# One matmul of 128 columns in place of two of 64 for half of each column-form tile, and a small VectorE operation moved

**Profile.** The page is one execution under the profiler, slowest core; times in us unless marked ns, Lnnn a source line. Parts: engine busy times, 40 slices in busy tenths (PEclk is TensorE's granted clock), DMA queues, the critical chain, the costliest instruction groups (busy, mean ns, idle before and its releaser), DMA issues.

```text
span 149.6 us, 4421 instructions
## 1 busy us (share of the span) xinstructions
PE 121.7 (81%) x1876; PEld 105.6 (71%) x1876; DVE 103.0 (69%) x211; ACT 38.6 (26%) x129; POOL 38.5 (26%) x56
## 2 busy tenths in 40 slices
PE   5978679998659979995969599979999999996200
PEld 5866569887559969994969477857999946794100
DVE  0357557799999956997599985788944274324772
ACT  3202123878611212120111197121000001111800
POOL 7998698997008400000000000000000010000010
PEclk9999999999999999999999999999999999999965
DMA  4999999999999999999999999999995000000003
GB/s 117 267 307 315 340 346 349 346 348 349 348 334 268 305 344 347 347 245 339 315 277 269 263 282 253 346 350 303 258 195 98 9 0 0 0 0 4 0 0 107
DMA packets 36181, 34.76 MB, mean 232 GB/s; under 512 B 2984, under 2 KB 35952, under 8 KB 36160
## 3 DMA queue, kind: packets, MB, share of 16 engines
q1 hardware_dynamic: 17920, 17.37, 41.5%
q10 hardware_dynamic: 17696, 16.98, 41.2%
q0 software_dynamic: 544, 0.12, 0.5%
HBM read 34.06 MB, written 0.39 MB: 230 GB/s over the span
## 4 chain that ended last, share of the span: by engine, by line
PE 38%; issue 23%; DMA 20%; DVE 12%; ACTq 2%; ACT 2%; POOLq 0%; POOL 0%; DVEq 0%
PE acc L829 23%; DMA raw<-in_L_gnn_wk 9%; DMA raw<-in_L_gnn_wo 7%; PE misc L933 6%; DVE wt L567 5%; DMA raw<-in_L_gnn_wq 5%; DVE scratch L578 4%; PE acc L933 2%; ACTq L296 2%; PE misc L976 1%; PE wide L882 1%; PE wide L843 1%; PE misc L897 1%; PE acc L909 1%; DVE small L632 1%
## 5 line engine op out<-in xcount | busy, mean ns | idle before, releaser
L567 DVE STREAM_TRANSPOSE wt<-raw 128x1024 f32<-128x1024 f32 x56 | 66.2, 1224 | 15.9 <-DMA raw<-in_L_gnn_wq 7.2
L829 PE MATMUL acc<-xT,wt 128*64 128x96 f32 x768 | 35.6, 248 | 9.0 <-issue 4.8
L829 PEld LDWEIGHTS acc<-xT,wt 128*64 128x64 f32 x768 | 32.6, 137 | 12.3 <-issue 6.7
L415 POOL TENSOR_TENSOR small<-small 96x1 f32<-96x1 f32 x2 | 1.1, 564 | 94.3 <-DVE small L636 94.3
L843 PE MATMUL wide<-wt,vT 128*96 128x256 f32 x64 | 14.6, 381 | 0.0
L829 PE MATMUL acc<-qT,wt 128*64 128x96 f32 x256 | 11.0, 247 | 3.0 <-DVE wt L567 3.0
L829 PEld LDWEIGHTS acc<-qT,wt 128*64 128x64 f32 x256 | 10.7, 137 | 3.2 <-ACT q2T L453 1.7
L829 PE MATMUL acc<-kT,wt 128*64 128x96 f32 x256 | 11.6, 247 | 1.1 <-issue 1.0
L843 PEld LDWEIGHTS wide<-wt,vT 128*96 128x96 f32 x64 | 10.1, 163 | 3.1
L829 PEld LDWEIGHTS acc<-kT,wt 128*64 128x64 f32 x256 | 10.8, 137 | 1.7 <-issue 1.4
L1017 PE MATMUL misc<-w_cols,kT 128*96 128x384 f32 (+1 forms) x32 | 8.8, 434 | 0.2 <-DVE kT L679 0.2
(11 more groups left out here) (159 smaller groups left out, 151.6 us busy)
## 6 DMA issues: line engine op xcount, KB each, us to landing
raw<-in_L_gnn_wk SPq DMA_DIRECT2D x8, 256.0 KB, 12.6
raw<-in_L_gnn_wk ACTq DMA_DIRECT2D x8, 256.0 KB, 11.7
raw<-in_L_gnn_wiq SPq DMA_DIRECT2D x8, 256.0 KB, 11.9
raw<-in_L_gnn_wiq ACTq DMA_DIRECT2D x8, 256.0 KB, 9.2
raw<-in_L_gnn_wik SPq DMA_DIRECT2D x8, 256.0 KB, 11.4
raw<-in_L_gnn_wik ACTq DMA_DIRECT2D x8, 256.0 KB, 8.8
raw<-in_L_gnn_wv SPq DMA_DIRECT2D x8, 256.0 KB, 11.6
raw<-in_L_gnn_wv ACTq DMA_DIRECT2D x8, 256.0 KB, 9.3
```

The lines of the kernel that those rows point to most:

```text
L567: nc.vector.transpose(o, i).then_inc(wt_ready, 1)
L829: last = nc.tensor.matmul(acc[turn % 2][c:c + PE_COLS, j * N:(j + 1) * N], wt[:, slot, at:at + PE_COLS], rhs[:, k, :], start=(k == 0), sto ...
```

**Timings so far.**

- median of 2 runs: 156.26 us (152.9 and 159.63)
- profiled execution: 151.39 us, span 149.6 us
- TensorE matmul (PE) busy: 121.7 us (81%), 1876 records
- TensorE weight load (PEld) busy: 105.6 us (71%)
- VectorE (DVE) busy: 103.0 us (69%)
- HBM read: 34.06 MB, 230 GB/s over the span
- chain that ended last: PE 38%, issue 23%, DMA 20%, DVE 12%

**Reference program.**

```python
q, k, v = x @ wq.T + bq, x @ wk.T + bk, x @ wv.T + bv
q2, k2, v2 = q @ wiq.T + biq, k @ wik.T + bik, v @ wiv.T + biv   # 16 heads of 64
scores = q2 k2^T / 8 + mask        # mask: softplus(edge type weight) at edges, -inf elsewhere
x = layernorm(x + (softmax(scores) @ v2) @ wo.T + bo)
h = x @ W
e = exp(-leaky_relu(al[src] + ar[dst]))          # al, ar = h @ a_l, h @ a_r
x = layernorm(x + elu(segment_sum(e * h[dst], src) / segment_sum(e, src)))
```

**Patch.** In the column form, the eight blocks of half `j = 0` are still two matmuls of 64 stationary columns each; those of half `j = 1` become one matmul of 128 each. This holds for the twenty tiles of `column_products` and the four of `project`. VectorE's operation on the edge weights, with its two waits, comes after tile 9 and not after tile 2.

```diff
-    PE_COLS = 64
+    PE_COLS = (64, 128)
...
+    ETW_AT = 9
...
                 transpose_tile(tile)
-                if tile == 2:
+                if tile == ETW_AT:
                     dve.wait_ge(etw_in, 16)
                     nc.vector.scalar_tensor_tensor(out=etw_a[:, :], in0=etw_all[:, :], scalar=-1.0,
                                                    in1=etw_all[:, :], op0=ALU.mult, op1=ALU.min
...
-                        for c in range(0, P, PE_COLS):
+                        for c in range(0, P, PE_COLS[j]):
                             at = k * TR + j * P + c
-                            last = nc.tensor.matmul(acc[turn % 2][c:c + PE_COLS, j * N:(j + 1) * N],
-                                                    wt[:, slot, at:at + PE_COLS], rhs[:, k, :],
+                            last = nc.tensor.matmul(acc[turn % 2][c:c + PE_COLS[j], j * N:(j + 1) * N],
+                                                    wt[:, slot, at:at + PE_COLS[j]], rhs[:, k, :],
                                                     start=(k == 0), stop=(k == KC - 1))
...
-                        for c in range(0, P, PE_COLS):
+                        for c in range(0, P, PE_COLS[j]):
                             w = k * TR + j * P + c
-                            last = nc.tensor.matmul(bank[c:c + PE_COLS, at + j * N:at + (j + 1) * N],
-                                                    wt[:, tile % NWT, w:w + PE_COLS], oT[:, k, :],
+                            last = nc.tensor.matmul(bank[c:c + PE_COLS[j], at + j * N:at + (j + 1) * N],
+                                                    wt[:, tile % NWT, w:w + PE_COLS[j]], oT[:, k, :],
```

**Outcome.** Run time went up by 3.1%.

The kernel became slower: the ratio of the time after to the time before is 1.031, with a 95% interval of 1.024 to 1.039. The profiled execution took 156.85 us, with a span of 155.1 us against 149.6 us.

What follows compares the result with a forecast made beforehand. TensorE was taken to set the pace where the change acts; 5.8 us of stops lost against 3.7 and 1.4 us of dearer tiles gave -0.7 us. Time set between the median and faster earlier times: 154.0 us, 150.5 to 157.5.

Steps and rivals of the forecast that it cites:

- four stops of TensorE: From 44 to 84 us in the column products: TensorE waits for instruction blocks, 5.8 us in all; fewer records should end this.
- The move of the small VectorE operation: Operation on edge weights, 0.12 us, waited for nothing at tile 2; moving it was claimed to be worth nothing.
- 0.34 us more per tile: Column-form tiles: 16 records of 128 columns at 105 ns replace 16 pairs of 64 at 84 ns, 21 ns more each.
- tiles 9 to 19 dearer: Column products from 44 to 84 us: 11 tiles at 0.34 us more each, 3.7 us gained in time.
- four projection tiles dearer: Output projection, 101 to 118 us: no stops to lose there, so its four tiles take 1.4 us more.
- -0.7 us: Net change forecast for the kernel from stops lost and dearer tiles, if the weight loads follow.
- The first nine tiles were to hide their extra time: Tiles 0 to 8 of the column products wait for VectorE and transfers, so their 0.34 us each should not show.
- The loads of the weight tiles were to follow: Weight loads, issued behind each tile's evacuation, were to move along with the tiles; condition for the net -0.7 us.
- The way to slower that was named: Stops not set by instruction count stay; kernel pays 15 x 0.34 = 5.1 us, about 160.5 us; slower given 0.18.

**Why the prediction was wrong.**

**Main cause.** TensorE sets the pace of the column products and of the projection, and with half of each tile as matmuls of 128 columns it needs 3.43 us for a tile in place of 2.66 us. In the projection there was nothing to win: its stretch grew from 18.96 to 21.93 us, 2.97 us of the span's 5.5 us. In the column products the eleven tiles from the tenth on cost 8.5 us more, and the stops of TensorE that went away gave back 6.9 us, counted from record start to record start; the stage ended 0.87 us later. The stage behind it, with wiv and the softmax, took 1.45 us more. With the column products alone put back to 64 columns the projection still took 21.93 us; with the projection alone put back it took 20.88 us, of which 1.76 us are a new stop, so 19.1 us without it.

**What was right.** The prediction took four stops of TensorE, 5.8 us, for waits for its own instructions, and said that fewer matmul records would end them. The restarts at 54.95, 69.53, 76.75 and 83.92 us came 1.3 to 1.7 us after a 16 KB instruction packet had landed (53.3, 68.2, 75.2 and 82.6 us), and between them lie 127 matmul records with their weight loads, or, from the first to the second, twice that, with a short pause of 0.31 us in the middle. With fewer records per tile the packets fell from 15 to 12, and to 9 with all matmuls at 128 columns, and the stops in the column products disappeared in both. The Trainium skill gives a size that fits, in "Advanced Engine Details and Errata", section ISA Cache: a cache line of 16 KB is 256 instructions. The trace agrees, with 254 instructions between stops and packets of 16 KB. The move of the small VectorE operation was called worth nothing; done alone it delayed the next transposes by 0.07 us and gave a ratio of 1.006 (0.998 to 1.014), which does not exclude a loss of up to 2 us.

**The step that failed: "0.34 us more per tile".** That was to be the price of 16 records of 128 columns in place of 16 pairs of 64, and all that the new form costs. It measured 0.77 us. The first part of the error is the price of a 128-column record: it was read as 105 ns from four records between two groups of transposes, and is 111.6 ns in a run, against 83 ns for the pair of 64, so 16 of them cost 0.46 us more. (Single starts in the trace of the kernel before show it: the four steps were 85, 111, 112 and 112 ns, and only the first, right behind the transposes, was short.) The second part was not in the sum at all: a change between the two forms in neighbouring matmuls costs 0.32 us there and back, and the change puts one more into every tile. Order alone shows it: with as many records of either form, but the form changing at every block, a tile took 5.66 us, as eight such changes give (5.67 us), and the kernel 209.97 us. In the projection the kernel before had four such changes, beside its transposes and other wide matmuls, and the changed one has eight; with the form changing from tile to tile there are four again, and the stretch took 20.70 us in place of 21.93 us, 0.31 us less for each. The price could have been read beforehand: in the trace of the kernel before, the steps into the 64-column matmuls at 117 us are 205 and 127 ns in place of 112 and 76, and those out of them 175 and 187 ns in place of 76 and 112. The Trainium skill has the rule without a price: "TensorEngine Tiling (Array Packing)", section Key Properties, says that changing the tiling mode, and not just the tile, drains TensorE. The trace agrees that the change costs time, 0.32 us for these shapes; whether a drain or a late weight load makes it, no run here shows.

**The sum with the measured sizes.** The prediction added up stops lost, tiles 9 to 19 dearer and four projection tiles dearer, to -0.7 us. With the measured price of a tile that is -5.8 + 11 x 0.77 + 4 x 0.77 = +5.8 us; the span grew by 5.5 us. That these are so close is partly luck. The four stops and the short pause cost 6.9 us and not 5.8 us (gaps of 1.28, 0.31, 2.10, 1.53 and 1.91 us between the starts of neighbouring records, where 0.04 us is usual), and the tiles between them took a little over 2.66 us, so the column products ended only 0.87 us later; two executions with the same column products lie 0.7 us apart there (85.76 and 85.05 us). The stage of wiv and the softmax added 1.45 us that the sum does not have. The median after, 157.27 us, lies inside the range that was given, 150.5 to 157.5 us, only because the scattered times before made the range wide.

**The first nine tiles were to hide their extra time**, since TensorE waited there for VectorE and transfers. This held for the end of that stretch only. From 22 us on TensorE set the pace itself, and the tenth tile started 0.2 us later.

**The loads of the weight tiles were to follow**, each issued when a tile's result has been evacuated. This failed in part. The scores came 2 us later (73.87 in place of 71.82 us), the softmax, transposes and loads behind them moved along, and the transposes of the first tile of wo waited 2.45 us for their load, against 1.01 us. With the form changing from tile to tile the column products even ended 1.3 us earlier than before, and the projection still started 0.7 us later. So time won in the column products is not handed on whole. The stage of wiv and the softmax took 16.3 and 16.5 us in two executions with the column products in 64 columns, 16.9 us with them all in 128, and 17.5 to 18.3 us in the three that change form once a tile or from tile to tile. What makes that load late there was not tried and stays open.

**The way to slower that was named** (the stops stay, and the dearer tiles are paid in full) did not happen. The stops went, and the kernel was slower all the same. Its time was also added up wrongly: 156.26 us and 15 x 0.34 us are 161.4 us and not 160.5 us.

**What to carry to other kernels.**

Fewer instructions bought time here only where the engine waited for instructions; where it did not, the price of the new form counted in full, and the projection paid 2.97 us for nothing. Price a new matmul form by its pitch in a long run of itself, and then count how often it stands next to another form: an order that looks neutral in record counts can cost more than the records, as it did here with 5.66 us a tile in place of 3.43 us. Read such steps from the starts of single records, also in the trace of the kernel before, and not from the mean of a short group between other work. If two forms must be mixed, choose the order with the fewest changes.

**What the runs showed of the hardware.**

- Two matmuls of 64 stationary columns each run side by side, with starts 6 to 7 ns apart: 83 ns per pair of f32 records with 96 moving columns, against 111.6 ns for one record of 128 stationary columns, at the full granted clock. The one matmul does the same work with half the records and takes a third longer.
- Changing between these two forms costs 0.32 us there and back: steps of 176 and 187 ns in place of 76 and 112, and of 205 and 127 ns in place of 112 and 76. With eight changes per tile it is 2.5 us of the tile's 5.66 us.
- An instruction stop does not follow from the form alone: with the projection alone put back to 64 columns a stop of 1.76 us came up in the projection, 49 records into a run that the kernel before, with the same matmuls there, went through without one. That it depends on where the blocks of 254 instructions end, and when their packets land, is likely and was not tried.
